# Layer norm statistics of the second attention: from bn_aggr on VectorE and pow on GpSimd to a Newton root on VectorE

### What is the reference?

```python
x = x + tanh(g_ffn[0]) * L0_ffn(layernorm(x))          # expert row of each token, weighted
x = x + tanh(g_xattn[1]) * L1_xattn(layernorm(x), ctx, ...)
# layernorm(x) = (x - mean) * rsqrt(var + 1e-5), over the 128 columns of a token
# L1_xattn: softmax(q k / sqrt(8) + attn_mask + 2 * side, padded keys -inf) v, then @ Wo
```

### Which lines change?

The attention that follows `FirstCombine` gets its rstd and nmr from `statistics`, which now works on one group's columns at a time (four groups of eight). VectorE calls it in its loop over the tiles, after the last bn_stats of each group. The bn_aggr operations on VectorE and the four roots on GpSimd go, as does GpSimd's wait for them ahead of its loop. The two memsets of the fill rows, which only the first attention needs, are now done in both.

```diff
-def statistics(nc, ph, core, name=""):
+def statistics(nc, ph, core, name="", groups=1):
...
-    def on_vector(dve):
+    def on_vector(dve, group=0):
         V = nc.vector
-        at, done = slice(0, NT), 0
+        at = slice(group * NT // groups, (group + 1) * NT // groups)
+        done = group * (8 + 3 * ROOT_STEPS)
...
-        dve.wait_ge(nmr_ready, 1)
+        dve.wait_ge(nmr_ready, group + 1)
...
-    if added is None:
-        root_on_vector, nmr_ready = statistics(nc, ph, core)
-    else:
-        nmr_ready = added.s["nmr_ready"]
+    root_on_vector, nmr_ready = statistics(nc, ph, core, groups=1 if added is None else added.NG)
...
-        if added is not None:
-            added.ready(pool)
-            for g in range(added.NG):
-                added.roots(pool, g)
         for i in range(-5, LAST):
...
-        if fills:
-            V.memset(fill_rows[:, :, 0:D], 0.0).then_inc(s["fill_ready"], 1)
-            V.memset(fill_rows[:, :, D:ROW], NOWHERE).then_inc(s["fill_ready"], 1)
+        V.memset(fill_rows[:, :, 0:D], 0.0).then_inc(s["fill_ready"], 1)
+        V.memset(fill_rows[:, :, D:ROW], NOWHERE).then_inc(s["fill_ready"], 1)
...
             added.add(dve, t)
             added.moments(dve, t - 1 if t % added.GROUP > 0 else -1)
-            added.aggregate(dve, t - 2 if t % added.GROUP > 1 else -1)
             if t % added.GROUP == added.GROUP - 1:
                 added.moments(dve, t)
-                added.aggregate(dve, t - 1)
-                added.aggregate(dve, t)
+                dve.wait_ge(added.s["summed"], t + 1)
+                root_on_vector(dve, t // added.GROUP)
```

More of the change, by code:

```diff
@@ L1736, in __init__ @@
         self.arrived = [ph.sem(f"rows_arrived{g}") for g in range(self.NG)]
-        self.m, self.half = ph.sb("moments", [P, NT, 2]), ph.sb("half", [P, self.GROUP])
-        self.veps, self.minus = ph.sb("veps", [P, NT]), ph.sb("minus", [P, NT])
-        self.s = {n: ph.sem(n) for n in ("added", "summed", "aggregated", "filled", "root_steps", "nmr_ready")}
+        self.s = {n: ph.sem(n) for n in ("added", "summed")}
     def load_rows(self, sp):
@@ L1757, in moments @@
         self.nc.vector.bn_stats(self.core.bn[:, t, :], self.core.x[:, t, :]).then_inc(self.s["summed"], 1)
[L1759 to L1780, removed]
 class Combine:
```

### Where does the old version spend its time?

How to read it: one execution, slowest core, us unless ns; L and a number is a source line. 1 busy time by engine, 2 the same in 40 slices (tenths; PEclk the granted TensorE clock), 3 DMA queues, 4 the chain that set the end, 5 groups by cost and what they waited for, 6 DMA issues and landing times.

```text
span 1480.3 us, 38773 instructions
## 1 busy us (share of the span) xinstructions
PE 1152.7 (78%) x12350; PEld 973.6 (66%) x12350; DVE 968.8 (65%) x3086; ACT 787.2 (53%) x2054; POOL 843.5 (57%) x1120
## 2 busy tenths in 40 slices
PE   2888883973888859967529996798888963999991
PEld 1677663872676637646529995466666753999991
DVE  3788983227999957668734434588788864555554
ACT  2677662332888725556227776576565531333333
POOL 0355767356777613374764554677899874333334
PEclk9999996995999969978559998899999985999996
DMA  5222330562232175060127778100000301777765
GB/s 144 95 99 104 96 101 24 165 196 81 102 115 102 59 291 226 2 190 31 53 66 205 212 208 214 57 2 6 16 17 21 102 23 58 233 235 237 237 203 172
DMA packets 144386, 177.72 MB, mean 120 GB/s; under 512 B 18986, under 2 KB 94268, under 8 KB 144192
## 3 DMA queue, kind: packets, MB, share of 16 engines
q1 hardware_dynamic: 133504, 154.22, 33.8%
q0 software_dynamic: 10688, 21.06, 4.1%
HBM read 119.16 MB, written 57.23 MB: 119 GB/s over the span
## 4 chain that ended last, share of the span: by engine, by line
PE 32%; POOL 7%; DVE 7%; issue 6%; ACT 3%; DMA 2%; SPq 1%; POOLq 0%; DVEq 0%; ACTq 0%
PE l3e_ps_h L1612 4%; PE l3e_ps_h L1614 4%; PE l3e_ps_y L1623 4%; PE l2e_ps_h L1612 4%; PE l2e_ps_y L1623 4%; POOL l_rows_in L1186 2%; PE l3a_ps_kv L2661 2%; PE l3a_ps_ym L2732 2%; PE l3a_ps_q L2645 1%; POOL l3a_cms L2554 1%; DVE x L714 1%; POOL l3a_nvt L2571 1%; POOL l3a_qc L2562 1%; PE l3e_ps_x L1604 1%; PE l3a_ps_t L2693 1%
## 5 line engine op out<-in xcount | busy, mean ns | idle before, releaser
L1653 ACT ACTIVATE l3e_sT<-l3e_ps_h 128x128 f32<-128x128 f32 x284 | 78.7, 277 | 134.3 <-PE l3e_ps_h L1614 121.7
L1706 POOL DMA_INDIRECT l_rows_out<-l3e_y,l3e_target x71 | 68.9, 970 | 137.9 <-DVE l3e_y L1688 133.8
L1664 DVE TENSOR_TENSOR l3e_hT<-l3e_sT,l3e_ps_h 128x128 f32<-128x128 f32 x284 | 81.6, 287 | 85.4 <-ACT l3e_sT L1653 75.9
L1650 ACT ACTIVATE l2e_hT<-l2e_ps_h,l2e_b1c 128x128 f32<-128x128 f32 x284 | 104.3, 367 | 56.0 <-PE l2e_ps_h L1612 39.5
L1612 PE MATMUL l3e_ps_h<-l3e_xT,l3e_w 128*128 128x128 f32 x568 | 111.0, 277 | 0.5 <-DVE l3e_xT L1677 0.5
L1612 PE MATMUL l2e_ps_h<-l2e_xT,l2e_w 128*128 128x128 f32 x568 | 110.9, 278 | 0.4 <-DVE l2e_xT L1677 0.4
L1614 PE MATMUL l3e_ps_h<-l3e_xT,l3e_w 128*128 128x128 f32 x568 | 110.6, 277 | 0.0
L1623 PE MATMUL l2e_ps_y<-l2e_w,l2e_hT 128*128 (+1 forms) x568 | 109.4, 276 | 0.0
L1706 POOL DMA_INDIRECT l_rows_out<-l2e_y,l2e_target x71 | 68.9, 971 | 70.9 <-DVE l2e_y L1686 56.5
L1623 PE MATMUL l3e_ps_y<-l3w_w,l3e_hT 128*128 (+1 forms) x568 | 109.3, 275 | 0.0
L1612 PEld LDWEIGHTS l3e_ps_h<-l3e_xT,l3e_w 128*128 128x128 f32 x568 | 87.0, 194 | 0.7 <-DVE l3e_xT L1677 0.7
(11 more groups left out here) (545 smaller groups left out, 3766.4 us busy)
## 6 DMA issues: line engine op xcount, KB each, us to landing
l3e_w<-in_L_ffn_W SPq DMA_DIRECT2D x142, 256.0 KB
l2e_w<-in_L_ffn_w SPq DMA_DIRECT2D x79, 256.0 KB, 4.6
l_rows_in<-l1f_empty SPq DMA_DIRECT2D x34, 528.0 KB, 6.7
l1a_side<-in_fside_Bx16xSxS SPq DMA_DIRECT2D x32, 512.0 KB, 3.5
l0e_w<-in_L_ffn_w SPq DMA_DIRECT2D x32, 256.0 KB, 3.1
l_rows_in<-l0a_fill_rows SPq DMA_DIRECT2D x15, 528.0 KB, 2.7
l_rows_out<-l0a_fill_rows SPq DMA_DIRECT2D x12, 512.0 KB
l2e_rows<-l_rows_in SPq DMA_DIRECT2D x71, 66.0 KB
```

The lines of the kernel that those rows point to most:

```text
L1650: nc.scalar.activation(hT[:, q % 2, f, :], ps_h[f][:, 0:SLOTS], act_func, **bias).then_inc(sems["h_ready"], 1)
L1653: nc.scalar.activation(sT[:, f, :], ps_h[f][:, 0:SLOTS], act_func).then_inc(sems["s_ready"], 1)
L1664: nc.vector.tensor_tensor(hT[:, q % 2, f, :], sT[:, f, :], ps_h[f][:, SLOTS:2 * SLOTS], ALU.mult).then_inc(sems["h_ready"], 1)
L1706: pool.indirect_dma_start(out=r.rows_out, out_offset=bass.IndirectOffsetOnAxis(ap=target[:, q % RING:q % RING + 1], axis=0), in_=y[:, q % ...
```

### How fast was the old version?

| what | us |
|---|---|
| median of 3 runs (lowest, highest) | 1486.04 (1482.05, 1486.86) |
| the profiled execution's own time | 1482.05 |
| its span in the trace | 1480.3 |
| VectorE busy over the span | 968.8 (65%) |
| GpSimd busy over the span | 843.5 (57%) |
| TensorE busy over the span | 1152.7 (78%) |
| 340 to 360 us: VectorE, GpSimd, TensorE busy; granted clock | 13.46, 14.48, 7.07; 0.50 |
| 400 to 420 us: VectorE, GpSimd, TensorE busy; granted clock | 18.23, 15.17, 17.24; 1.00 |
| GpSimd L352 l1a_side, 128x1024, mean of 32 | 2.368 |
| GpSimd L343 l1a_kbd, 128x512, mean of 32 | 1.070 |
| GpSimd L359 x<-x,l1a_shift, 128x128, typical | 0.45 |

### Faster or slower?

The kernel now needs 0.90% more time.

| | before | after |
|---|---|---|
| median of the runs, us | 1486.45 | 1499.67 |
| lowest to highest, us | 1482.05 to 1489.54 | 1497.56 to 1501.20 |
| ratio, 95% interval | | 1.0090 (1.0061 to 1.0119) |
| the profiled execution's own time, us | 1482.05 | 1497.47 |
| its span, us | 1480.3 | 1495.7 |

The account below looks back on a forecast made before the run. The bound was the first masked score, with VectorE too busy behind it to catch up. Loop 3.3 us behind the old score, plus 9.4 us contention, less 1 us: +11.7 us, 1497.5 us, range 1489 to 1502.

Parts of the forecast that it names:

- the seam: Stretch up to layer-1 attention's first masked score, forecast 12.7 us later; VectorE behind it too busy to win it back.
- The chains: In VectorE's loop over the additions: four chains of 18 small operations, 3.1 us each, 12.4 us in all.
- the work removed: In VectorE's loop: 32 aggregates of 0.08 us each go, giving back 2.6 us.
- The standing still: VectorE's loop: nine early GpSimd operations each stop VectorE for all but about 0.25 us, 9.4 us more.
- The strongest other way: VectorE's loop: 128-column adds slip between GpSimd's accesses; 3.3 us added, about 2 won back, 1487.5 us; within 0.3% 0.14.
- the last term: Layer-1 attention's first subtraction, no longer blocked by GpSimd: GpSimd's lead returns perhaps 1 us.
- The extra memset: At the stage's start: an added memset of 1 us falls into a wait.

### Why was the prediction right, and where two terms missed?

The change made the kernel 13.2 us slower, 1486.45 to 1499.67 us, where 1497.5 us was forecast in a range of 1489 to 1502. The main cause is work added on VectorE ahead of the first masked score of layer 1, in two parts of nearly one size. Four chains of 18 small dependent operations lengthen its loop from 17.1 us to 27.6 us. And GpSimd, freed from its roots, does three tiles' work at that time, which makes VectorE stand still for another 9.3 us. The old wait of 6.5 us for GpSimd goes. That is 13.4 us up to the first masked score of this attention, and the rest of the attention, 168 us long, gave none of it back.

**What bounds the seam.** The prediction took the first masked score as the end of a serial stretch behind which VectorE is too busy to catch up. That held. With six Newton steps instead of three in each chain, the first masked score came 7.19 us later and the kernel took 1507.88 us, 8.2 above the kernel after. The third masked score and the start of the next stage were 13.3 and 14.0 us late, like the first with 13.4.

**The chains.** Forecast were 3.1 us for a chain on eight columns, from the chain on 32 columns in layer 0, and a loop 9.8 us longer. A chain took 3.13 us; the loop grew by 10.5. What was mis-sized there is the work removed: the 32 bn_aggr operations were forecast to give back 2.6 us, 0.08 each, and gave 2.0, as the loop without its four chains still takes 15.1 us (27.6 - 4 x 3.13) against 17.1. An operation on eight columns took 0.17 us against 0.19 on 32, and a dependent one started 0.20 us after the one before it against 0.22 to 0.23, so that the chain on 32 columns took 3.6 us (27.93 to 31.52 us in layer 0, where the forecast read about 31.3). A chain's price is mainly its number of operations. Done once for all 32 columns instead of four times for eight, the kernel took 1488.79 us, 1.0010 of before (0.9992 to 1.0029): that takes nearly all of the loss away, as three chains go and as GpSimd no longer meets VectorE's loop, and it leaves the first masked score 2.2 us late.

**The standing still.** The forecast was that nine early GpSimd operations would stop VectorE for 9.4 us; it was 9.34, all of it in the second group's chain. That the two agree so closely is in part luck. The forecast had the nine operations meet VectorE "while VectorE still adds", and took the same 0.25 us off for each. With GpSimd's start moved so that they met additions and bn_stats for the most part, only 7.9 us were lost. The near-full price belongs to the chain, where no bn_stats stands between the operations that are held. The causal test was to hold GpSimd back until the chains are done, with no operation removed: VectorE's loop fell from 37.0 to 27.6 us and the time from 1499.67 to 1495.25 us. With GpSimd held back only behind its first tile, the time was 1493.86 us. So 4 to 6 us of the loss could be undone by a wait, and the chains are the main part of what remains. The Trainium skill, SBUF — State Buffer, section "Who interferes with whom", states that an instruction of VectorE with two SBUF inputs contends with a GpSimd instruction that reads SBUF, that the shared port pair is an exclusive lock, and that the order of issue decides who blocks. The trace agrees: a VectorE operation of 0.17 us that started 0.11 us after a side addition of 2.35 took 2.27.

**The strongest other way**, that additions of 128 columns slip between GpSimd's accesses, was not put to the test by the change itself, since GpSimd met the chain and not the additions. With its start moved onto the third group's additions, single additions took 2.23 us instead of 0.33. It was wrong.

**The step that missed** is the last term: GpSimd's lead was to return about 1 us, because the first subtraction would no longer be blocked. The first two subtractions did run free, in 1.22 us each instead of 2.19 and 2.10. The time went into the next wait. In the timelines of before and after, VectorE's next operation behind them, the first reciprocal, came 10.88 and 10.43 us after the first masked score:

```profile
369.50 0.26 DVE L615 RECIPROCAL l1a_rden<-l1a_ps_b 128x16 f32<-128x16 f32 x1 [1.48 <-PE l1a_ps_b L446]
```

```profile
380.87 0.26 DVE L607 RECIPROCAL l1a_rden<-l1a_ps_b 128x16 f32<-128x16 f32 x1 [2.87 <-PE l1a_ps_b L440]
```

The idle time before it grew from 1.48 to 2.87 us, ended by TensorE's product with the values of the first tile. That product needs the first subtraction only, so the 0.88 us saved on the second could not bring it forward. TensorE's rows in the same timelines, before and then after:

```profile
368.12 1.33 PE L446 MATMUL l1a_ps_b<-l1a_vbd,l1a_pT 128*64 128x18 f32 x32
369.38 0.69 PE L419 MATMUL l1a_ps_s<-l1a_kbd,l1a_qT 32*64 32x256 f32 x16
```

```profile
371.81 1.16 PE L413 MATMUL l1a_ps_s<-l1a_kbd,l1a_qT 32*64 32x256 f32 x16 [21.34 <-DVE l1a_s L583]
...
378.97 1.85 PE L440 MATMUL l1a_ps_b<-l1a_vbd,l1a_pT 128*64 128x18 f32 x32
380.75 1.16 PE L413 MATMUL l1a_ps_s<-l1a_kbd,l1a_qT 32*64 32x256 f32 x16
```

The same 32 products with the values took 1.33 us before and 1.85 after, the same 16 score products 0.69 and 1.16: in the kernel after, the granted clock was still at its lower level, 1.2 GHz. The third masked score, which follows, came 11.63 us after the first one before and 11.57 after: of the 0.97 us saved on the first subtraction 0.06 were left.

One more trace shows the term without the slow clock. In the kernel in which GpSimd was let go only after the second chain, both subtractions ran free as well (1.22 us each), but TensorE was at its upper level by then:

```profile
375.46 1.06 PE L442 MATMUL l1a_ps_b<-l1a_vbd,l1a_pT 128*64 128x18 f32 x32
376.44 0.69 PE L415 MATMUL l1a_ps_s<-l1a_kbd,l1a_qT 32*64 32x256 f32 x16
376.57 0.26 DVE L609 RECIPROCAL l1a_rden<-l1a_ps_b 128x16 f32<-128x16 f32 x1 [1.98 <-PE l1a_ps_b L442]
```

There the third masked score came 10.21 us after the first, and the attention from its first masked score to the next stage took 166.58 us, against 167.72 before and 168.28 after. With GpSimd held back until all chains were done, the subtractions were blocked again (2.16 and 2.12 us), the value product also took 1.06 us, and the same distances were 11.10 and 167.47 us. So at the upper level free subtractions are worth 0.9 us, near the 1 us that was forecast. By these traces the kernel after lost it to the longer time that its TensorE ran at the lower level: instead of 1 us won, 0.6 us were lost. The stretch from 10 to 15 us behind the first masked score shows the clock, in the kernel before, the kernel after and the kernel let go after the second chain (stretch and its length, busy us and count of PE, PEld, DVE, ACT, POOL, then the granted clock, DMA share, GB/s):

```profile
368.62:373.62 5.00, 4.50 (x84) 3.74 (x83) 3.88 (x6) 4.11 (x11) 3.78 (x3) 0.99 0.22 71
```

```profile
380.44:385.44 5.00, 5.00 (x48) 4.08 (x48) 3.94 (x6) 2.94 (x6) 3.27 (x3) 0.60 0.20 72
```

```profile
377.03:382.03 5.00, 4.31 (x80) 3.45 (x72) 4.52 (x7) 4.11 (x11) 3.79 (x4) 1.00 0.34 107
```

Why the clock rose later in the kernel after stays open. Its TensorE had stood idle for 21.3 us, as the second tile's scores wait for the first masked score, but the idle time alone does not order the traces. Behind 16.3 us idle (GpSimd held until the chains were done) the value product already ran at the upper level; in the kernel before, behind 7.8 us, it took 1.33 us and was so not wholly at that level. Each kernel has one trace, and no run set the clock by itself.

**The extra memset** of 1.0 us was forecast to fall into a wait at the stage's start. The traces show it there: VectorE's last copy of the stage ahead starts at 325.99 us before and 324.38 after, and the first addition follows 9.05 and 9.09 us later, in the kernel after with the memsets between. No run has it alone.

### What carries over to other kernels?

Before work is taken off an engine, look at what that engine will do with its freedom, and whose operations it will then meet: here the freed GpSimd cost nearly as much (9.3 us) as the added chains (10.5 us). A chain of dependent small operations on VectorE is priced mainly by its number of operations, 0.20 us for each dependent one on 8 columns and 0.22 to 0.23 on 32, so run it once over all columns where the consumers can wait, and price every copy that stands ahead of the first consumer. A lead won on one engine is worth only what the next wait leaves of it.

### What did the runs show of the hardware?

Width did not protect the small operations: VectorE operations on eight columns were held as long as additions on 128 (2.27 and 2.23 us beside a side addition). Tensor_scalar with a single SBUF input was held too (L205, 1.01 us), which the prediction had not counted on; bn_stats with one input was not (0.28 us beside a side addition of 2.40). VectorE can hold GpSimd in the same way. In the kernel before, the subtraction that the side addition had blocked until 362.23 us then ran until 363.32, and GpSimd's next key spread, 1.04 us by itself, took 2.03:

```profile
362.18 2.03 POOL L343 TENSOR_TENSOR l1a_kbd<-l1a_kT,l1a_own 128x512 f32<-128x512 f32 x1
```

The trace of before also holds a counterpart, in the next stage's chain beside a GpSimd memset, which only writes:

```profile
526.48 0.95 POOL L1990 MEMSET l1f_empty<- 128x1024 f32 x1
526.59 0.21 DVE L200 TENSOR_TENSOR mean<-bn 128x32 f32<-128x32 f32 x1
...
526.84 0.19 DVE L202 SCALAR_TENSOR_TENSOR l1f_gap<-l1f_gap 128x32 f32<-128x32 f32 x1
526.95 0.52 DVE L203 TENSOR_SCALAR l1f_spread<-l1f_spread 128x32 f32<-128x32 f32 x1
```

The operations with two inputs passed beside it (0.21 and 0.19 us), the tensor_scalar was held to the memset's end (0.52 us). The Trainium skill, SBUF — State Buffer, section "Who interferes with whom", counts `tensor_scalar` among the operations that can take both ports, and excepts a GpSimd instruction that only writes from the contention with two SBUF inputs; both rows agree.
